# Other PSUM banks for two matmul stages of a linear-attention and channel-mix layer

## The diff under test

The y stage takes the same eight banks in another order, those of Q first, and the kf stage uses two banks in turn where it used four. Nothing else differs: the same instructions, operands and order on every engine.

```diff
@@ stage_y
-        ybanks = [3, 4, 5, 6, 0, 1, 7, 2]
+        ybanks = [0, 1, 7, 2, 3, 4, 5, 6]
@@ stage_kf
         for m in range(NCH):
-            bk = (5, 6, 3, 4)[m % 4]
+            bk = 5 + m % 2
             acquire("t", bk)
```

## What the kernel has to compute

```python
# one batch row: x is [4096, 1024]
q = softmax(x @ Wq, axis=-1);  k = softmax(x @ Wk, axis=-2);  v = x @ Wv
ctx = (k.T @ v) * scale
y = (q @ ctx) / 1024
x = layernorm(x + y @ Wo + bo)
x_prev = concat([0, x[:-1]])
xr = mu_r * x + (1 - mu_r) * x_prev
xk = mu_k * x + (1 - mu_k) * x_prev
r = sigmoid(xr @ W_r.T)
k_act = relu(xk @ W_k.T) ** 2
out = layernorm(x + r * (k_act @ W_v.T))
```

## The kernel as it stood

| | |
|---|---|
| kernel before, 3 runs | 1389.13 us median, 1292.04 to 1395.15 us |
| the profiled execution | 1293.28 us |
| its span on the slowest core | 1291.7 us (cores 1276.3 to 1291.7 us) |
| TensorE matmul busy | 1105.2 us (86%) |
| VectorE busy | 629.3 us (49%) |
| ScalarE busy | 356.5 us (28%) |
| granted TensorE clock, mean of the slowest core | 0.952 |
| TensorE waits put down to ACT qexp | 44.3 us, 14 times |
| TensorE waits put down to DVE xk | 24.2 us, 4 times, longest 18.3 us |
| TensorE waits put down to DVE y_bf | 3.4 us, 5 times |

### Profiler output for the unedited kernel

The page is one execution under the profiler, slowest core; times in us unless marked ns, Lnnn a source line. Parts: engine busy times, 40 slices in busy tenths (PEclk is TensorE's granted clock), DMA queues, the critical chain, the costliest instruction groups (busy, mean ns, idle before and its releaser), DMA issues.

```text
span 1291.7 us, 16632 instructions; the slowest of 8 cores (1276.3 to 1291.7 us)
## 1 busy us (share of the span) xinstructions
PE 1105.2 (86%) x5968; PEld 582.9 (45%) x5968; DVE 629.3 (49%) x1080; ACT 356.5 (28%) x612; POOL 112.2 (9%) x177
## 2 busy tenths in 40 slices
PE   0899899999994999979989998997997998995563
PEld 0344478888882444434434433443443443442221
DVE  0233430312210274585478379269359458647716
ACT  0233200000001232532442342352352244243113
POOL 4342000000010000100100100100010010010000
PEclk9999899999997999989989998998998998998877
DMA  9779992000048231652753564366266275235011
GB/s 124 104 107 116 107 111 51 1 1 2 1 136 186 70 129 67 165 196 66 179 192 118 149 193 148 99 162 228 66 163 217 82 190 195 66 132 195 0 66 65
DMA packets 63631, 149.99 MB, mean 116 GB/s; under 512 B 7936, under 2 KB 24320, under 8 KB 63232
## 3 DMA queue, kind: packets, MB, share of 16 engines
q0 software_dynamic: 42000, 115.35, 38.6%
q1 hardware_dynamic: 21552, 33.58, 7.8%
HBM read 163.59 MB, written 27.26 MB: 148 GB/s over the span
## 4 chain that ended last, share of the span: by engine, by line
PE 73%; DVE 8%; issue 7%; DMA 7%; ACT 3%; POOL 1%; DVEq 0%; ACTq 0%; POOLq 0%
PE pb L154 73%; DVE xw L154 3%; DMA x_bf<-xT 3%; DMA xbfw<-xT 2%; DMA wslot<-wscr_wq 1%; DVE xk L154 1%; DVE st_var L154 1%; DVE hbuf L154 1%; ACT L154 1%; DMA wslot<-wscr_wv 1%; ACT st_rstd L154 1%; POOL x_bf L154 1%; ACT qexp L154 1%; DVE st_mr L154 1%; DVE xr L154 1%
## 5 line engine op out<-in xcount | busy, mean ns | idle before, releaser
L154 PE MATMUL pb<-xbfw,wslot 128*128 128x512 bf16 x512 | 126.8, 412 | 53.6 <-ACT qexp L154 36.8
L154 PE MATMUL pb<-xr,wslot 128*128 128x512 bf16 x512 | 125.9, 384 | 33.5 <-DVE xk L154 24.2
L154 PE MATMUL pb<-wk_bf,x_bf 128*128 128x512 bf16 x512 | 113.1, 384 | 35.6 <-DMA x_bf<-xT 35.6
L154 PE MATMUL pb<-ka,wslot 128*128 128x512 bf16 x512 | 114.7, 386 | 20.5 <-DVE ka L154 10.5
L154 DVE CAST v_sb<-pb 128x256 bf16<-128x256 f32 x128 | 54.3, 425 | 155.3 <-PE pb L154 155.3
L154 PE MATMUL pb<-xk,wslot 128*128 128x512 bf16 x512 | 124.8, 384 | 0.0
L154 PE MATMUL pb<-wv_bf,x_bf 128*128 128x256 bf16 x1024 | 115.7, 276 | 7.3 <-DVE v_sb L154 5.1
L154 PE MATMUL pb<-v_sb,kexp 128*128 128x256 bf16 x1024 | 114.3, 275 | 7.5 <-issue 4.8
L154 DVE TENSOR_TENSOR ka<-ka 128x512 bf16<-128x512 bf16 x64 | 27.2, 425 | 177.8 <-ACT ka L154 177.8
L154 PE MATMUL pb<-y_bf,wslot 128*128 128x512 bf16 x512 | 111.8, 379 | 1.0 <-DVE y_bf L154 1.0
L154 PE MATMUL pb<-qexp,ctx_bf 128*128 128x512 bf16 x512 | 111.8, 379 | 0.0
(11 more groups left out here) (72 smaller groups left out, 1050.0 us busy)
## 6 DMA issues: line engine op xcount, KB each, us to landing
xw<-xT SPq DMA_DIRECT2D x64, 256.0 KB, 5.6
wslot<-wscr_wq POOLq DMA_DIRECT2D x16, 1024.0 KB, 8.8
wslot<-wscr_wo POOLq DMA_DIRECT2D x16, 1024.0 KB, 8.5
wslot<-wscr_wr POOLq DMA_DIRECT2D x16, 1024.0 KB, 8.1
wslot<-wscr_wk POOLq DMA_DIRECT2D x16, 1024.0 KB, 8.2
wslot<-wscr_wv POOLq DMA_DIRECT2D x16, 1024.0 KB, 7.6
outT<-xw SPq DMA_DIRECT2D x64, 256.0 KB, 3.9
x_bf<-xT POOLq DMA_DIRECT2D x64, 128.0 KB, 5.4
```

The lines of the kernel that those rows point to most:

```text
L154: inst = getattr(e, m)(*a, **k)
```

## Forecast, written ahead of the run

Where the change acts, the prediction had VectorE, not TensorE, set the pace. Seven delays of 2.4 us, 17 us on 1293.3 us, gave 1310 us; it predicted 1311 us, range 1304 to 1328 us.

## On the chip

The edit cost 1.6% of the run time.

| | before | after |
|---|---|---|
| median | 1292.78 us (10 runs) | 1313.44 us (9 runs) |
| ratio to before, 95% interval | | 1.0162 [1.0150, 1.0174] |
| profiled execution, its span | 1293.28 us, 1291.7 us (core 1) | 1311.22 us, 1309.7 us (core 4) |

The change costs 1.62%, 20.9 us on 1292.8 us. Single executions of these two kernels and of two of the experiments' kernels fell in a disturbed state of the chip, such as the 1397.78 us of one run of after; the medians count them, the ratios leave them out.

A forecast was written before the change was run, and what follows sets the result against it.

The forecast's parts named there:

- VectorE sets the start of r: Before r, TensorE has ended y and idles 0.86 us until VectorE's first y read frees bank 3.
- 4 reads x 0.61 us = 2.4 us later in each window: At r's start, the first block waits for five y reads instead of one, 2.4 us later.
- r's second block adds nothing, kf in two banks costs nothing, y gains nothing: In r, kf and y, no further effect: bank 4 follows bank 3 by 0.61 us, y never waited for banks.
- Nothing gives the time back, 7 x 2.4 = 17 us: The window's cycle runs through TensorE from r, so the delay stays all seven times: 17 us on 1293.3 us.
- The rival, that the later wait of 6.12 us in Q takes it up: A later wait for the other chain, as in Q, absorbs r's delay, leaving 1293 us; no separate chance given.
- The clock: Slower TensorE matmuls after the idle time before r: possibly 10 to 17 us more, not included in the 1310 us.
- all-or-nothing rival: Idle before r slows matmuls as in Q, 1.5 to 2.5 us each time; 1320 to 1327 us, chance one in four.

## Afterwards

### Why the prediction was right in its mechanism and short of the loss

The main cause: the r stage needs bank 3 first, and the new order of y's banks frees it after five of VectorE's 0.61 us reads and not after one. With that order alone the kernel took 1313.43 us, where the whole change took 1313.44; with r moved to the banks that y now writes first, and all else of the change kept, it took 1297.26 us, a ratio of 1.0006 [0.9979, 1.0034] to before.

- **VectorE sets the start of r** was right in most windows. r starts when VectorE, behind with mixing the window, has read the y block in r's bank. The share of VectorE in the whole span, 49%, hides this; the stage shows it. The prediction also took it that where no idle time stands ahead of r the two engines end together. That was not so everywhere: in 14 of 48 windows of the kernel before TensorE ended y last, by up to 0.5 us.
- **4 reads x 0.61 us = 2.4 us later in each window** was right where VectorE had been last: r started 28.36 us behind the second half of Q, where it had been 25.97 us, so 2.39 us. With bank 3 as the eighth and last block of y it started 4.18 us later than before. On the mean of all windows the change cost 2.3 us, as the windows in which TensorE had been last had some of the delay already.
- **r's second block adds nothing, kf in two banks costs nothing, y gains nothing** was right: r's first 16 matmuls, its first two blocks, still ran without a break, kf had no idle time ahead of it in either trace (124.8 us busy before, 124.1 after), and y was busy for 111.8 us in both.
- **Nothing gives the time back, 7 x 2.4 = 17 us** was right, with about 16 us measured. The rival, that the later wait of 6.12 us in Q takes it up, did not come: that wait stayed (44.3 us of waits for ScalarE's reads of Q in both traces). With the wait left whole and its idle time filled with unneeded matmuls, cores 0 to 3 needed 636.8 us from the first r to the seventh, six windows on, against 622.9 us with r on the banks that y writes first: 13.9 us, 2.3 us a window.
- **The clock** is the step that failed, the term of the sum that was mis-sized. The forecast of 1310 us had 0 for it, and a lower granted clock behind the longer wait came in as an all-or-nothing rival, at one chance in four, with 1.5 to 2.5 us lost in every window and 1320 to 1327 us in all. Measured in the trace of the kernel after, it came in 32 of 56 r stages, at 1.1 to 1.6 us each, 4.9 us on the mean core. Filling the wait with ten matmuls that nobody needs took it away: every r took 14.36 us again and the kernel 1308.68 us, 4.8 us less than with y's new order alone.

So the forecast was 17 us and 1.3%, and the measured loss 20.9 us and 1.62%. By the profiles it is made of about 16 us of waiting (2.39 us in the first window and 2.3 us in each of the six others) and about 4.9 us of lower clock, 21 us in sum. The time of 1311 us was 2.4 us short of 1313.44 us. The largest chance was put on a change of under 2%, and the loss is one, but with an interval of 1.0150 to 1.0174 it is far from no difference. The clock term belonged in the sum with part of its price. The trace of the kernel before shows the clock kept in r behind 0.86 us of idle time (16 matmuls in 3.61 us) and in the ow stage behind 1.47 us (64 matmuls in 13.97 us), and lost behind the 6.12 us in Q (32 matmuls in 8.46 to 9.45 us, where they take 7.0 at full clock). The new idle time ahead of r, 1.78 to 3.35 us, lay between them. The row of ow, of the kernel before on core 1:

```profile
729.94 13.97 PE L154 MATMUL pb<-ka,wslot 128*128 128x512 bf16 x64 [1.47 <-DVE ka L154]
```

### What to carry to other kernels

Where one engine reads a stage's PSUM banks late and in a row, the next stage's first bank should be the first that is read; each place further back costs one read (0.61 us here), every time round, with no work added. When such a wait grows, price TensorE's clock behind it as well, as a chance for each window rather than all or nothing. A kernel's bank lists are best checked in pairs: who takes this bank next, and how many reads of a late engine stand before its own.

### What the runs showed of the hardware that was not expected

The fall of the clock behind a wait of 2 to 3.5 us did not grow with the idle time shown just ahead of it. In the kernel after, the 13 r stages behind 1.78 to 1.95 us of idle kept 2.4 GHz (as behind 1.93 us on core 4 at 921.41 us). Of the 31 behind 1.96 to 2.85 us 29 were slow (as behind 1.97 us at 706.47 us), of the 8 behind 3.02 or 3.03 us 3, and the 4 behind 3.25 to 3.35 us kept 2.4 GHz again. With y's order alone, core 0 kept it behind 3.15 us of idle:

```profile
592.86 3.61 PE L154 MATMUL pb<-xr,wslot 128*128 128x512 bf16 x16 [3.15 <-DVE y_bf L154]
```

With bank 3 last, where the idle time was 3.54 us and more, all 28 r stages of cores 0 to 3 were slow. What decides in between was not settled. The idle time itself varies because VectorE fixes the start of r, 28.36 us behind the second half of Q, while that half, slow behind its own wait, took 8.4 to 10.0 us: what the clock costs there only shortens the idle time before r. One consequence of the uneven falls is that cores with the same program drift apart: from r(0) to r(6) the cores of after needed 639.2 to 643.3 us, those of before 622.9 to 623.7 us.
